# Two interleaved streams: the work is cut into finer pieces, and each engine takes the pieces of both streams by fixed lists of places

## What was changed

No operation is added or taken out. The times at the yields go; instead each engine has two lists of places, one for each stream, and the n-th piece of a stream stands at the n-th place of its list. More yields cut the work into smaller pieces (each expert half, each value projection, each step of the rotation, each copy of the stacks). One wait of TensorE, for the stacks of l2, moves into `l2_scores`.

```diff
-COURSE, SKEW = 438, 0
+COURSE = 438.00
+
+PE_PLACES = (
...
+)
+DVE_PLACES = (
+    (
...
+        52.40, 52.44, 56.01, 56.16, 59.02, 61.57, 61.99, 74.37, 77.19, 82.66, 82.66, 83.97, 85.93, 87.98, 94.74, 95.97, 99.84, 100.35, 100.73, 103.17,
+        108.56, 112.72, 112.72, 112.72, 115.92, 116.53, 118.90, 120.07, 121.08, 128.24, 128.34, 132.48, 132.52, 132.52, 136.03, 136.03, 137.68,
...
+    (
...
+        55.99, 56.11, 59.00, 59.04, 61.59, 72.76, 74.36, 75.21, 77.21, 85.91, 85.91, 85.91, 95.07, 95.51, 95.51, 96.97, 98.74, 102.60, 112.70, 114.74,
+        116.78, 119.39, 119.50, 120.05, 120.05, 120.05, 120.05, 127.50, 128.20, 128.30, 132.48, 132.48, 132.54, 132.54, 136.05, 137.66, 143.88,
...
-        def lane(sequence, s):
+        def lane(sequence, places, s):
 
             for c in range(TURNS):
-                for at in sequence(c, s):
-                    yield COURSE * c + SKEW * s + at
+                for n, _ in enumerate(sequence(c, s)):
+                    yield COURSE * c + places[s][n]
...
# VectorE, the preparation of q and k in l3
-                    yield at + 101
+                    yield
                     l3_unit(s, L, 0)
+                    yield
                     l3_sines(s, L, 1)
+                    yield
                     l3_cosines(s, L, 0)
+                    yield
                     l3_rotated(s, L, 1)
-                    yield at + 110
+                    yield
                     l3_clamp_q(s, L)
+                    yield
                     l3_unit(s, L, 1)
+                    yield
                     l3_sines(s, L, 3)
+                    yield
                     l3_cosines(s, L, 1)
+                    yield
                     l3_rotated(s, L, 3)
...
-            woven(sequence)
+            woven(sequence, DVE_PLACES)
```

More of the change, by code:

```diff
@@ L32 @@
 LN_EPS = 1e-5
-COURSE, SKEW = 438, 0
+COURSE = 438.00
+PE_PLACES = (
+    (
[12 rows of a table added]
+    ),
+    (
[12 rows of a table added]
+    ),
+)
+ACT_PLACES = (
+    (
[9 rows of a table added]
+    ),
+    (
[9 rows of a table added]
+    ),
+)
+DVE_PLACES = (
+    (
[10 rows of a table added]
+    ),
+    (
[10 rows of a table added]
+    ),
+)
+POOL_PLACES = (
+    (
+        -0.60, 1.56, 7.02, 7.09, 41.72, 42.14, 42.47, 72.48, 86.43, 100.95, 101.09, 101.09, 178.05, 180.44, 180.48, 181.29, 181.33, 198.27, 200.33,
+        246.52, 246.52, 246.56, 246.56, 339.48, 340.52, 410.30,
+    ),
+    (
+        1.54, 1.70, 37.90, 43.06, 43.06, 72.39, 72.45, 100.93, 100.93, 101.07, 176.31, 176.31, 180.46, 180.46, 181.31, 181.32, 181.35, 198.84, 204.51,
+        246.54, 246.54, 246.78, 306.03, 339.50, 408.47, 411.40,
+    ),
+)
 E0, F0 = 8, 512
@@ L509, in build, with woven @@
         by_row = rows.rearrange("b p d -> (b p) d")
-        def lane(sequence, s):
+        def lane(sequence, places, s):
             for c in range(TURNS):
-                for at in sequence(c, s):
-                    yield COURSE * c + SKEW * s + at
-        def woven(sequence):
-            lanes = [lane(sequence, s) for s in S2]
+                for n, _ in enumerate(sequence(c, s)):
+                    yield COURSE * c + places[s][n]
+        def woven(sequence, places):
+            lanes = [lane(sequence, places, s) for s in S2]
             due = {s: next(lanes[s]) for s in S2}
@@ L1139, in sequence @@
                     for j in range(4):
-                        yield 282 + 6.8 * i + 1.7 * j
+                        yield
                         l4_scores(s, i, j)
-                    yield 290.3 + 6.8 * i
+                    yield
                     l4_values(s, i)
-                yield 298.5
+                yield
                 sums(s, 2, "rows16", l4_oin, l4_dn)
-                yield 300
+                yield
                 spread(s, 2, l4_rb, l4_bc)
-                yield 302
+                yield
                 l4_out(s)
-                yield 306.5
+                yield
                 transpose_x(s, 6)
-                yield 308
+                yield
                 transposed(s, 6)
                 l5_gates(s)
-                yield 316
+                yield
                 l5_hidden(s, "h1", l5_hA, 4, l5_h0, None, (0,))
-                yield 319.5
+                yield
                 l5_hidden(s, "h1", l5_hA, 4, l5_h0, None, (1,))
-                yield 327
+                yield
                 l5_hidden(s, "h2", l5_hB, 6, l5_h1, l5_h1, (0,))
-                yield 330.5
+                yield
                 l5_hidden(s, "h2", l5_hB, 6, l5_h1, l5_h1, (1,))
-                yield 338
+                yield
                 l5_out(s)
-                yield 345
+                yield
                 transpose_x(s, 7)
-                yield 347
+                yield
                 transposed(s, 7)
                 l6_project(s)
[L1170 to L1173, removed]
+                yield
+                yield from l6_project_v(s, range(3))
+                yield
+                yield from l6_project_v(s, (3,))
+                yield
                 l6_denominator(s)
                 for h in range(H3 + 2):
-                    yield 367 + 2.2 * h
+                    yield
                     if h > 1:
@@ L1512, in sequence @@
                     for j in range(4):
-                        yield 283 + 6.8 * i + 1.7 * j
+                        yield
                         l4_square(s, i, j)
-                yield 298
+                yield
                 l4_keep_o(s)
-                yield 307
+                yield
                 keep_xT(s, 6)
[L1519 to L1525, removed]
+                yield
+                yield from l5_silu(s)
+                yield
+                yield from l5_gelu(s, 4, l5_hB, "l5_h1s", l5_h1)
+                yield
+                yield from l5_gelu(s, 6, l5_hC, "l5_h2s", l5_h2)
+                yield
                 keep_xT(s, 7)
-                yield 350
+                yield
                 l6_angles(s, 0)
+                yield
                 l6_angles(s, 1)
-                yield 355
+                yield
                 for n in range(4):
@@ L1537, in sequence @@
                     if p < 4:
-                        yield 372 + 4.4 * p
+                        yield
                         l6_masked(s, 8 + 2 * p)
+                        yield
                         l6_masked(s, 9 + 2 * p)
-                    yield 374.5 + 4.4 * p
+                    yield
                     l6_keep_o(s, p)
-                yield 416.5
+                yield
                 keep_xT(s, 8)
-                yield 419
-                l7_silu(s)
-                yield 423
+                yield
+                yield from l7_silu(s)
+                yield
                 l7_sigmoid(s)
-            woven(sequence)
+            woven(sequence, ACT_PLACES)
             blocks(BLOCKS1, BLOCKS7)
@@ L2042, in l7_route @@
                     v.tensor_tensor(counted[:, at + 2, :], counted[:, at + 1, :], onehot[:, 2, at + 1, :], ALU.add).then_inc(l7_routed[s], 1)
-                yield 0
+                yield
                 l1_sum(s)
+                yield
                 spreads(s)
-                yield 2.4
+                yield
                 normed(s, 0)
-                yield 9
-                l2_kq(s)
-                yield 15
+                yield
+                yield from l2_kq(s)
+                yield
                 l2_vals(s)
@@ L2069, in sequence @@
                     at = 86 * L
-                    yield at + 92
+                    yield
                     l3_reduce(s, L, 0)
+                    yield
                     l3_clamp(s, L, 0)
-                    yield at + 94.5
+                    yield
                     link(l3_sines(s, L, 0))
-                    yield at + 96.5
+                    yield
                     l3_reduce(s, L, 1)
+                    yield
                     l3_clamp(s, L, 1)
-                    yield at + 98.5
+                    yield
                     l3_rotated(s, L, 0)
-                    yield at + 101
+                    yield
                     l3_unit(s, L, 0)
+                    yield
                     l3_sines(s, L, 1)
+                    yield
                     l3_cosines(s, L, 0)
+                    yield
                     l3_rotated(s, L, 1)
-                    yield at + 110
+                    yield
                     l3_clamp_q(s, L)
+                    yield
                     l3_unit(s, L, 1)
+                    yield
                     l3_sines(s, L, 3)
+                    yield
                     l3_cosines(s, L, 1)
+                    yield
                     l3_rotated(s, L, 3)
@@ L2102, in sequence @@
-                    l3_divide(s, L, 1)
-                    yield at + 157
+                            yield
+                            yield from l3_divide(s, L, 0)
+                    yield
```

(87 more changed lines are left out.)

191 lines of the change are left out of this document (100 added, 91 removed), and 58 rows, old and new, of tables (ACT_PLACES, DVE_PLACES, PE_PLACES).

## The program it belongs to

```python
x = L0_attn_x                                   # (8, 256, 128)
x = ln(x + linear_attention(x, ...))            # stage 0, all sequences
x = ln(x + one_of_8_experts(x, ...))            # stage 1, all sequences
x = ln(x + latent_rope_attention(x, ...))       # l2: 16 heads, softmax
x = ln(x + local_transformer(x, ...))           # l3: two layers L = 0, 1, 8 heads, window 64
x = ln(x + taylor_attention(x, ...))            # l4
x = ln(x + bit_mlp(x, ...))                     # l5
x = ln(x + cosine_attention(x, ...))            # l6: 16 heads, causal
x = ln(x + shared_and_2_of_8_experts(x, ...))   # l7, routed part over all sequences
...
# in each layer of l3
q = l2norm(q) * qs
k = l2norm(k) * ksc
q, k = rotary_xpos(q, k)
o = local_attention(q, k, v)
```

## The kernel as it stood

| | before |
|---|---|
| median of three runs | 2033.57 us (2032.06 to 2035.42) |
| profiled execution, its own time | 2039.78 us |
| its span | 2037.8 us |
| mean granted clock of TensorE | 0.854 |
| TensorE busy | 1515.4 us, 74% |
| VectorE busy | 1008.0 us, 49% |
| ScalarE busy | 859.4 us, 42% |
| GpSimd busy | 400.1 us, 20% |

### One profiled run, no edit

How to read it: one execution, slowest core, us unless ns; L and a number is a source line. 1 busy time by engine, 2 the same in 40 slices (tenths; PEclk the granted TensorE clock), 3 DMA queues, 4 the chain that set the end, 5 groups by cost and what they waited for, 6 DMA issues and landing times.

```text
span 2037.8 us, 28441 instructions
## 1 busy us (share of the span) xinstructions
PE 1515.4 (74%) x9958; PEld 1211.0 (59%) x9958; DVE 1008.0 (49%) x3000; ACT 859.4 (42%) x2466; POOL 400.1 (20%) x388
## 2 busy tenths in 40 slices
PE   5493968779777686887969678788686868878570
PEld 5392746657566474766757557575564747656560
DVE  4533665731546556523455766325466565144224
ACT  1131555643515455454325655525163564552220
POOL 2303051310010414100020432100205041000115
PEclk7696979889988898989969898899788988899795
DMA  8363000000000000000000000000000000000671
GB/s 351 120 235 142 1 1 1 1 1 1 0 3 9 1 1 1 1 1 0 1 11 1 1 1 1 1 1 1 11 1 1 1 1 1 1 1 1 203 218 56
DMA packets 36077, 70.50 MB, mean 35 GB/s; under 512 B 4960, under 2 KB 25056, under 8 KB 34912
## 3 DMA queue, kind: packets, MB, share of 16 engines
q1 hardware_dynamic: 23936, 58.32, 8.1%
q0 software_dynamic: 3072, 6.30, 0.9%
q10 hardware_dynamic: 8928, 4.07, 0.7%
HBM read 49.40 MB, written 19.27 MB: 34 GB/s over the span
## 4 chain that ended last, share of the span: by engine, by line
PE 55%; DVE 22%; ACT 9%; issue 6%; POOL 5%; DMA 2%; SPq 2%; ACTq 0%; DVEq 0%; POOLq 0%
PE P L593 50%; DVE scr L489 3%; PE P L845 2%; POOL scr L2239 1%; ACT opr L1291 1%; ACT scr L1392 1%; DVE tiny L1776 1%; DVE scr L1841 1%; PE P L827 1%; POOL rstd L2248 1%; DVE scr L1826 1%; DVE stats L1715 1%; DVE xall L1727 1%; PE P L700 1%; DVE tiny L1807 1%
## 5 line engine op out<-in xcount | busy, mean ns | idle before, releaser
L593 PE MATMUL P<-scr 128*128 128x64 f32 (+4 forms) x2112 | 262.9, 340 | 11.8 <-ACT scr L1392 8.2
L593 PE MATMUL P<-opr 128*128 128x256 f32 (+1 forms) x896 | 202.2, 323 | 54.1 <-ACT opr L1298 26.7
L593 PE MATMUL P<-scr,resident 128*128 128x256 f32 (+2 forms) x1200 | 236.8, 354 | 3.8 <-ACT scr L1234 3.8
L2248 POOL TENSOR_TENSOR rstd<-ve,const 128x2 f32<-128x2 f32 x64 | 45.6, 714 | 966.5 <-DVE ve L1721 956.4
L593 PEld LDWEIGHTS P<-scr,resident 128*128 128x128 f32 (+1 forms) x1200 | 203.2, 200 | 28.7 <-ACT scr L1234 4.4
L593 PEld LDWEIGHTS P<-scr 128*128 128x128 f32 (+2 forms) x2112 | 182.3, 152 | 62.0 <-issue 11.9
L593 PEld LDWEIGHTS P<-opr 128*128 128x128 f32 x896 | 153.9, 212 | 99.4 <-issue 77.4
L1858 DVE CUSTOM_DVE_ANT_0 scr<-P,const,tiny 128x128 f32<-128x128 f32 (+1 forms) x256 | 94.2, 414 | 96.1 <-PE P L593 95.6
L1354 ACT ACTIVATE scr<-scr,tiny 128x128 f32<-128x128 f32 (+1 forms) x256 | 113.8, 445 | 62.8 <-DVE tiny L1858 62.3
L593 PE MATMUL P<-resident,shT 128*128 128x512 f32 x192 | 109.5, 722 | 32.5 <-DVE scr L1826 19.4
L593 PE MATMUL P<-opr,constr 128*128 128x256 f32 x512 | 109.9, 311 | 29.8 <-DVE scr L1767 29.2
(11 more groups left out here) (233 smaller groups left out, 2802.4 us busy)
## 6 DMA issues: line engine op xcount, KB each, us to landing
resident<-in_l SPq DMA_DIRECT2D x39, 384.0 KB, 4.3
resident<-in_l SPq DMA_DIRECT2D x23, 578.0 KB, 6.6
rows<-resident SPq DMA_DIRECT2D x4, 2688.0 KB, 28.8
scr<-rows ACTq DMA_DIRECT2D x62, 64.0 KB, 4.2
rows<-scr SPq DMA_DIRECT2D x62, 64.0 KB, 4.1
resident<-in_l SPq DMA_DIRECT2D x1, 3114.0 KB, 10.9
resident<-in_l SPq DMA_DIRECT2D x1, 2816.0 KB, 18.1
small<-in_small SPq DMA_DIRECT2D x1, 2588.0 KB, 14.2
```

The lines of the kernel that those rows point to most:

```text
L593: return pe.matmul(out_, lhsT, rhs, start=start, stop=stop)
L2248: g.tensor_tensor(rstd[s][:, :], ve[s][:, :], C("mhalf", 0, 2), ALU.pow).then_inc(rstd_ready[s], 1)
```

## Forecast, written ahead of the run

TensorE was taken to bound the kernel where both streams have attention, VectorE the preparation of q and k in l3. Terms of 12, about 10 and some 4 us took about 26 off 2033.6: 2008 us, range 1976 to 2037.

## Timing with the edit

New time over old: 0.9583, so faster.

The changed kernel took 1949.44 us (median of four runs, 1947.02 to 1952.34) against 2034.49 us for the kernel before: a ratio of 0.9583, 95% interval 0.9571 to 0.9594, or 85 us less. The profiled execution took 1951.81 us.

The account below looks back on a forecast made before the run.

Parts of the forecast that it names:

- the norms: At layer norms and turn boundaries, stream 0's places run ahead of stream 1's: a sixth of 57.7 us off, about 10 us.
- The preparation of q and k: In l3, 1.5 us off TensorE's wait in two layers of four turns: 12 us.
- The finer pieces: Finer pieces of copies, gates and value projections should give some 4 us more, by estimate.
- Stages with TensorE full can give nothing back: Where TensorE is full, no time can be gained, so the whole is about 26 us off the path.
- The way to the other side: In-order queues wait for the late stream at eight preparations and 34 norms: some 29 us more, 2063 us; slower: 0.19.

Follow-up runs that it names:

- the slowest kernel: The kernel before with finer pieces at its old nominal times and stream 1's places all 3 later on every engine: 2192.41 us, ratio 1.0734.

## Looking back

### Why the prediction had the way right and the size wrong

The forecast was 2008 us, with 1976 to 2037 as the range; the kernel took 1949.44. The way was right, the size was a third of what came: 26 us forecast, 85 measured.

**The main cause: the order outside the loops over heads, above all at the norms.** In the kernel before both streams reach a layer norm within 0.9 to 2.0 us of each other, and TensorE has nothing to do while the norm runs through VectorE and GpSimd. In the changed kernel stream 0's last pieces of a stage stand ahead of a part of stream 1's on TensorE, VectorE and ScalarE, its norm runs under stream 1's products, and it leads by 3.5 to 9.9 us. TensorE's waits for normed rows fell from 88.6 to 34.6 us, and its idle time from 522.4 to 439.1 us, while its busy time stayed (1515.4 and 1510.7 us). Those 54.0 us are the largest part of the 83.3. With the new order outside the loops over heads alone the kernel was 48.1 us faster and those waits fell to the same 34.6 us; with it in the loops alone it was 23.1 us slower and they stayed at 88.5, and the loss was all busy time (24.4 us more, with 3.8 us less idle time). With both halves put together it was 70.5 us faster: loops that are ordered for the lead are the second part of the cause, and by themselves a loss.

**The term that failed: the norms.** The prediction said that TensorE stands still behind the layer norms because both streams reach them together, which the runs bear out, and then took "a sixth of the 57.7 us, about 10 us" off those waits (all but the start and the end of the run). In the same stretch of the changed kernel they are 8.9 us, so 48.8 us went: the sixth should have been five sixths. The order inside the loops over heads had no term at all; on top of the rest it was worth 22 us. The error was to judge the lead by the few places of VectorE's list that were read in l3. What hides a norm is the other stream's products that stand on TensorE between a stream's output and its next transpose; TensorE's lists, which the prediction does not use, give that order. The trace shows it at the end of l5, where stream 0's output stands ahead of both steps of stream 1's second hidden layer and its output, and stream 0's next transpose waits for nothing.

**The preparation of q and k.** The prediction took 1.5 us off the wait for the first pair of heads in eight places, two layers of l3 in four turns: 12 us. The waits fell from 78.5 to 55.3 us, 23 us; in the place that the prediction looked at, from 8.17 to 3.37 us. But all of it came in the four places of the first layer (39.6 to 16.3 us, some 5.8 each); in the second layer they stayed at 39.1 us. The sum is half of what came, and that it is no further off is luck: one place was taken for eight.

**The finer pieces.** The prediction gave them some 4 us by estimate. Alone, with the two streams in line, they cost 91.0 us; with the new lists they are worth some 35 us, since the lists with the pieces joined again, each at the median of its places, reach 50.1 us of the 85. The estimate treated as an addition what has its sign set by the rest of the order.

**"Stages with TensorE full can give nothing back."** It was the reason for stopping at 26 us, and it is not what failed. l5 had TensorE busy for 40.61 of 43.80 us in turn 2, and of the 3.2 us of idle time in it 1.8 us went. What the sentence leaves out is what such a stage does for the chain at its border: its products are what hides a norm there.

**The way to the other side.** The prediction feared that an in-order engine would wait for the late stream while the other's work is ready, at 2063 us. In sum the changed lists don't do that, but other orders that put a lead between the streams lost time. A constant lag of 3 on the old pieces made the kernel 128.5 us slower, though its waits for normed rows fell to 66.8 us. The new order in l5 alone made it 16.9 us slower, though l5 itself became 4.3 us shorter (l5 and the stage behind it together stayed at 109.8 us). The price is in two parts. One is idle time: 48.8 us more with the constant lag (with l5 alone it was 13.0 us less). The other is the clock: TensorE's busy time for the same matmuls rose by 85.8 us with the lag, and by 28.0 us with l5 alone, where the granted clock fell from a mean of 0.854 to 0.819 and 0.842. Weighted with the clock that the trace shows granted at each moment, the busy time stays nearly the same: 1338.0 us before, 1349.2 with the lag, 1339.5 with l5 alone. The prediction had no term for that, and needed none for the changed kernel, at 0.856.

The page "TensorE: Matmul & The Clock Gate" of the Trainium skill says, in its section "What's actually happening", that the lower clock is the default and activity releases it. The rows agree as far as they go: 0.66 in the window in which TensorE was busy for 16.86 of 25 us, 1.00 in the next with 24.89.

What stays open: which of the pieces outside the loops carry the 48.1 us was not taken apart further by a run. The waits say the norms (54.0 us less) far more than the preparation (9.3 us less), and that is a reading of waits, not a run. Other waits outside the loops fell as well: in the changed kernel those behind the norm inside l3 by 15.2 us and those ahead of l2's values by 12.7. Why a lag on all engines costs so much is open too.

### What to carry to other kernels

Where two streams share engines that run in order, look at what stands between one stream's last product and its next first one on the busiest engine: if it is only the same step of the other stream, both wait for every short chain together. Here it paid to let one stream lead by about such a chain or more at the end of each stage, with the next stage ordered for streams that arrive so; the same lead put into one stage alone, or as a constant everywhere, cost time here. And judge an order by both idle and busy time of TensorE, since a lost clock shows as busy.

### What the runs showed that was not expected

The same 9958 matmuls were busy for 1510.7 to 1626.5 us in orders that do the same work, as the mean granted clock went from 0.856 to 0.810. Weighted with the clock granted at each moment, it is 1327 to 1351 us in all eleven kernels, so most of the difference is the clock. "Trainium Kernel Development and Optimization" of the Trainium skill, section "Performance Expectations", says that matmul busy time is a bad metric of how close a kernel is to the roofline. These runs agree, though what moves it here is the clock, where the page gives the pipelining of matmuls as the reason: the slowest kernel (2192.41 us) has the most of it.

Moving pieces of a stage that takes a tenth of the turn changed the stages beside it by as much as the stage itself: with l5 alone in the new order, -4.3 us there, +3.6 us ahead of it and +4.3 us behind it, in one turn (the mean of the two streams; the last two stages together took 109.8 us both times).
